# Local attention's projections by parts, its shift of rows as products, and three dense experts behind the sparse ones

**Profiler page.** One profiled execution on the slowest core, in us unless ns is written; L12 is line 12 of the kernel. 1 busy time (PEld: TensorE's weight loads), 2 busy tenths in 40 slices (PEclk: granted clock), 3 DMA queues, 4 the chain that ended last, 5 costly groups with the idle time before them and its releaser, 6 DMA issues. The chain is left out here.

```text
span 4656.3 us, 82135 instructions
## 1 busy us (share of the span) xinstructions
PE 4167.5 (90%) x30120; PEld 2818.6 (61%) x30120; DVE 3118.0 (67%) x7290; ACT 2798.2 (60%) x5661; POOL 1805.0 (39%) x1876
## 2 busy tenths in 40 slices
PE   6999999988969999999999999958999999974895
PEld 4555555546736777777777777744555555533784
DVE  6677777767757666666666666536777777757645
ACT  3666666667837676676676676624666666652421
POOL 3222222204546555555455455413322222201843
PEclk8999999999989999999999999978999999986998
DMA  6655555526020001010010101026655555502255
GB/s 149 138 110 103 108 103 107 97 33 203 1 77 24 17 27 44 8 54 17 29 42 17 45 17 37 5 54 143 123 106 110 102 106 107 92 19 67 83 169 180
DMA packets 208430, 357.46 MB, mean 77 GB/s; under 512 B 26697, under 2 KB 116940, under 8 KB 204441
## 3 DMA queue, kind: packets, MB, share of 16 engines
q1 hardware_dynamic: 200448, 341.82, 32.7%
q0 software_dynamic: 7584, 10.39, 0.6%
HBM read 257.48 MB, written 114.98 MB: 80 GB/s over the span
## 5 line engine op out<-in xcount | busy, mean ns | idle before, releaser
L728 DVE TENSOR_REDUCE xa_m_part<-xa_ring 128x1 f32<-128x512 f32 x2048 | 1319.2, 686 | 495.1 <-PE xa_ring L879 479.7
L652 ACT ACTIVATE xa_ex<-xa_sc 128x1024 f32<-128x1024 f32 x1024 | 991.5, 1022 | 116.1 <-PE xa_sc L865 100.9
L879 PE MATMUL xa_ring<-xa_ks,xa_q_base 48*128 48x512 f32 x2048 | 520.3, 499 | 166.4 <-DVE xa_m_part L728 131.8
L1059 ACT ACTIVATE lt_p<-lt_bank,lt_stat,lt_rq 128x128 f32<-128x128 f32 (+1 forms) x768 | 365.0, 479 | 344.7 <-DVE lt_stat L1029 338.9
L1046 POOL TENSOR_SCALAR lt_p<-lt_p,lt_stat 128x192 f32<-128x192 f32 x384 | 345.7, 900 | 543.0 <-DVE lt_stat L1036 540.3
L893 PE MATMUL xa_pv<-xa_ex,xa_vs 128*17 128x256 f32 x8192 | 549.0, 386 | 1.8 <-issue 1.8
L879 PEld LDWEIGHTS xa_ring<-xa_ks,xa_q_base 48*128 48x128 f32 x2048 | 202.1, 186 | 496.5 <-DVE xa_m_part L728 431.5
L865 PE MATMUL xa_sc<-xa_q_base,xa_ks 50*128 50x256 f32 x4096 | 422.8, 302 | 25.9 <-ACT xa_ex L652 3.6
L865 PEld LDWEIGHTS xa_sc<-xa_q_base,xa_ks 50*128 50x128 f32 x4096 | 347.0, 188 | 119.2 <-ACT xa_vs L639 24.6
L1791 PE MATMUL lt_bank<-lt_wqk,lt_xt 128*128 128x512 f32 x768 | 366.3, 600 | 2.1 <-ACT lt_xt L1585 1.1
L1559 POOL TENSOR_TENSOR lt_nrm<-lt_nrm,minus_half 128x16 f32<-128x16 f32 x96 | 280.8, 2925 | 128.3 <-DVE lt_nrm L1685 128.2
(11 more groups left out here) (305 smaller groups left out, 8402.7 us busy)
## 6 DMA issues: line engine op xcount, KB each, us to landing
xa_ks<-keys SPq DMA_DIRECT2D x372, 256.0 KB
keys<-xa_kp SPq DMA_DIRECT2D x128, 512.0 KB, 3.8
xa_cx<-in_ctx_t SPq DMA_DIRECT2D x64, 512.0 KB
lt_wqk<-in_lt_wqkv SPq DMA_DIRECT2D x6, 2048.0 KB
places<-in_moe_blank SPq DMA_DIRECT2D x47, 258.0 KB, 9.0
moe_xs<-places SPq DMA_DIRECT2D x47, 258.0 KB
lt_w<-in_lt_w SPq DMA_DIRECT2D x6, 1536.0 KB
xa_q_base<-xa_m_rows SPq DMA_DIRECT2D x512, 2.0 KB
```

The costliest lines, as they stand in the source:

```text
L652: act.activation(x.ex[:, n % x.NE, :, :], x.sc[n % 2][:, :, :], ACT.Exp).then_inc(*x.ex_done.one())
L728: dve.tensor_reduce(x.m_part[:, i % 2, qt, h, ch:ch + 1], x.bank(n + odd), AX.X, ALU.max).then_inc(*x.dve_out.one())
L879: pe.matmul(x.bank(n + odd), x.q_base[rows, pair, b * S + qt * P:b * S + (qt + 1) * P], x.ks[unit % x.NU][rows, pair % 4, ch * 512:(ch + 1 ...
L1059: act.activation(self.p[:, n % 5, to], s[:, at], ACT.Exp, bias=t3[:, 1, q:q + 1], scale=st.scale_of(b, h, slice(q, q + 1)) if st.scale is ...
```

**Timings so far.**

| what | before |
|---|---|
| median time | 4651.04 us |
| the profiled execution's own time | 4658.13 us |
| its span | 4656.3 us |
| TensorE busy | 4167.5 us (90%) |
| VectorE busy | 3118.0 us (67%) |
| ScalarE busy | 2798.2 us (60%) |
| GpSimd busy | 1805.0 us (39%) |

**Reference program.**

```python
def shift_tokens(t):
    a, s = jnp.split(t, 2, -1)
    s = jnp.pad(s, ((0, 0), (1, 0), (0, 0)))[:, :-1]
    return jnp.concatenate([a, s], -1)
def attn_layer(x, Wqkv, qs, ksc, Wo):
    q, k, v = jnp.split(x @ Wqkv, 3, -1)      # 256 -> 3 x 1024, 16 heads of 64
    ...                                       # l2norm, scales, rotary, windows of 64
    return out @ Wo
for i in range(6):
    x = attn_layer(shift_tokens(x), ...) + x
    x = ffn_layer(shift_tokens(x), ...) + x   # layernorm, W1, gelu gate, W2
# experts: every token picks 8 of 64, at most 256 tokens for each
g = jnp.einsum('ech,ehi->eci', buf, w_gate)
u = jnp.einsum('ech,ehi->eci', buf, w_up)
y = jnp.einsum('eci,eih->ech', jax.nn.silu(g) * u, w_down)
out = jnp.zeros((n, h), jnp.float32).at[token].add(y_slots * w_slot[:, None])
```

**Patch.** In the local stage the weights of q, k and v are loaded in six parts a layer into buffers of the feed-forward, and split there by ScalarE (high) and VectorE (low); the features are split too, and each projection is three one-pass products. The shifted half of the features is made by two products with a constant that holds an identity one column to the right of its diagonal, in place of DMAs and transposes. Only the last job's feed-forward gets its shift in that way ("roll"); the others keep their DMAs. The values and the tables have one buffer instead of two. The copy of x that is added at the end is made on ScalarE first and stored later, and fetched before the end. The ticks of all steps are new. In the experts' stage the last three dense experts run behind the sparse ones, between the sums of the eight tiles; four of these sums are done by TensorE, each finished tile is stored at once, and low parts of the early dense units move from GpSimd to VectorE.

```diff
-    TICKS, HEADS, FEATURES, SHIFT = 24, 24.14, 15.17, 82.7
+    TICKS, HEADS, FEATURES, LOW, ROLL = 24, 24.18, 16.45, 17.33, 61.35
...
-            self.wqk, self.wval = sb("wqk", [P, 2, KC, 2 * INNER]), sb("wval", [P, KC, INNER])
+            self.wp = sb("wp", [P, 2, 3, KC, INNER], F32R)
...
-            self.kt, self.v = sb("kt", [P, 2, HP, S]), sb("v", [P, 2, 2, INNER])
+            self.kt, self.v = sb("kt", [P, 2, HP, S]), sb("v", [P, 2, INNER])
...
+            if kind == "load_part":
+                on.wait_ge(*self.idle[step])
+                on.wait_ge(self.w_low, self.vacant[step])
+                for k in range(KC):
+                    sp.dma_start(self.raw(half)[k], w[:, sec, k, at]).then_inc(*self.wp_in[sec][half].one())
...
+    def raw(self, half):
+        flat = self.u[:, :, :].rearrange("p m s -> p (m s)")
+        return (flat[:, 0:512], flat[:, 512:1024]) if half == 0 else (
+            flat[:, 1024:1536], self.gl[:, :, :].rearrange("p a s -> p (a s)"))
...
+    # ScalarE
+            elif kind == "split":
+                for k, raw in enumerate(self.raw(half)):
+                    act.activation(self.wp[:, 0, sec, k, half * 512:half * 512 + 512], raw,
+                                   ACT.Copy).then_inc(*self.w_high.one())
...
+    # VectorE
+            elif kind == "x_low":
+                dve.tensor_tensor(lo, self.bank(at)[:, :].rearrange("p (k s) -> p k s", k=KC), hi.bitcast(F32),
+                                  ALU.subtract).then_inc(*self.freed(at)[0].one())
+            elif kind == "split":
+                for k, raw in enumerate(self.raw(half)):
+                    low = dve.tensor_tensor(self.wp[:, 1, sec, k, at], raw, self.wp[:, 0, sec, k, at].bitcast(F32),
+                                            ALU.subtract)
...
+    def by_parts(self, pe, bank, par, tile, sec, half):
+        for k in range(KC):
+            for xpart, wpart in PARTS:
+                mm = pe.matmul(bank[:, :], self.xt[:, par, xpart, k, tile * P:(tile + 1) * P],
+                               self.wp[:, wpart, sec, k, half * 512:half * 512 + 512],
+                               start=(m == 0), stop=(m == 3 * KC - 1))
...
-                for k in range(KC):
-                    for q in range(2):
-                        src = c.x[:, 2 * b + q, 0:P] if k == 0 else self.xs[:, par, q, :]
-                        tr = pe.transpose(bank[:, (2 * k + q) * P:(2 * k + q + 1) * P], src, c.ident[:, :])
+                for q in range(2):
+                    pe.transpose(bank[:, q * P:(q + 1) * P], c.x[:, 2 * b + q, 0:P], c.ident[:, :])
+                pe.matmul(bank[:, S:2 * S], c.x[:, 2 * b, P:D], self.next[:, :], start=True, stop=False)
+                pe.matmul(bank[:, S + P:2 * S], c.x[:, 2 * b + 1, P:D], self.next[:, 0:P], start=False,
+                          stop=True).then_inc(*self.gen_full.one())
...
+            elif kind == "roll":
+                pe.matmul(bank[:, 0:S], self.next[:, 0:P], c.x[:, 2 * b:2 * b + 2, P:D], start=True, stop=False)
+                pe.matmul(bank[:, P:S], self.next[:, P:S], c.x[:, 2 * b, P:D], start=False,
+                          stop=True).then_inc(*self.gen_full.one())
...
-DENSE = 17
+DENSE, LAST = 17, 3
...
+    ADDED_BY_PE = (4, 5, 6, 7)
...
+            if s < LATER and s >= LATER - 3 * LAST and (LATER - s) % 3 == 0:
+                self.plan.append(("parts", DENSE - (LATER - s) // 3))
+        ups, downs = ([(kind, u) for u in range(units, self.units)] for kind in ("up", "down"))
+        adds = [("add", t) for t in range(NT)]
+        self.plan += ups[:-1] + adds[:1] + ups[-1:]
+        for n, step in enumerate(downs):
+            self.plan += [step, *adds[n + 1:n + 2]]
+        self.plan += adds[len(downs) + 1:]
...
+            elif kind == "add" and n in self.ADDED_BY_PE:
+                self.fetched(on, n)
+                on.wait_ge(self.h_done, self.units)
+                for k in range(8):
+                    mm = pe.matmul(self.sum_bank(n), c.ident[:, :], self.yt(n)[:, k * D:(k + 1) * D],
+                                   start=(k == 0), stop=(k == 7))
+                mm.then_inc(*self.pe_summed.one())
```

More of the change, by code:

```diff
@@ L1397, in __init__ @@
         self.order()
-        kinds = ("features", "proj", "turn", "values", "wo", "ft", "w1", "w2")
+        kinds = ("features", "proj", "turn", "values", "wo", "roll", "ft", "w1", "w2")
         banked = [s for s in self.plan if s[0] in kinds]
         self.use = {s: n for n, s in enumerate(banked)}
+        for j in range(2, DEPTH * B):
+            assert self.use["features", *divmod(j, B)] > self.use["values", *divmod(j - 2, B), 1, 1]
+        self.split = {s[1:]: n + 1 for n, s in enumerate(s for s in self.plan if s[0] == "split")}
+        self.idle, self.splits, self.vacant = {}, {}, {}
+        after, loads, splits, held = (self.gen_full, 0), 0, 0, [0, 0]
+        for s in self.plan:
+            if s[0] == "load_part":
+                self.idle[s], loads = after, loads + 1
+                self.vacant[s], held[s[3]] = held[s[3]], self.split[s[1:]]
+            elif s[0] == "split":
+                splits += 1
+            elif s[0] == "gate":
+                assert loads == splits
+                self.splits[s], after = splits, None
+            elif s[0] == "w2" and s[3] == 1:
+                after = self.gen_full, self.use[s] + 1
     def job(self, l, b):
@@ L1407, in order @@
         put = self.plan.append
-        put(("load_front", 0))
-        for b in range(2):
-            put(("shift", 0, b))
+        put(("load_part", 0, 0, 0))
+        put(("load_part", 0, 0, 1))
+        put(("load_scl", 0))
+        put(("load_small",))
         put(("load_mask",))
-        put(("load_values", 0))
+        put(("split", 0, 0, 0))
+        put(("features", 0, 0))
+        put(("x_low", 0, 0))
         put(("tables", 0))
+        put(("split", 0, 0, 1))
+        put(("clear",))
+        for half in range(2):
+            put(("load_part", 0, 1, half))
+        put(("park",))
+        for half in range(2):
+            put(("load_part", 0, 2, half))
+        put(("load_b2", 0))
         for n in range(3):
             put(("load_back", 0, n))
-        put(("features", 0, 0))
-        put(("shift", 0, 2))
         jobs = [(l, b) for l in range(DEPTH) for b in range(B)]
@@ L1421, in order @@
             for tick, kind, *a in self.TABLE:
+                if kind == "fs" and j + 1 == len(jobs):
+                    tick, kind = self.ROLL, "roll"
                 timed.append((self.TICKS * j + tick, len(timed), (kind, l, b, *a)))
@@ L1430, in order @@
                 timed.append((self.TICKS * j + self.FEATURES, len(timed), ("features", l2, b2)))
-                if l2 == 0 and b2 + 2 < B:
-                    timed.append((self.TICKS * j + self.FEATURES, len(timed), ("shift", 0, b2 + 2)))
+                timed.append((self.TICKS * j + self.LOW, len(timed), ("x_low", l2, b2)))
+        for n, half in enumerate(self.FIRST):
+            timed.append((half, len(timed), ("split", 0, 1 + n // 2, n % 2)))
+        end = self.TICKS * (len(jobs) - 1)
+        timed.append((end + 30, len(timed), ("fetch",)))
+        for b in range(B):
+            timed.append((end + (56, 60, 64, 100)[b], len(timed), ("fetched", b)))
         heads = self.at.steps(0, [(j, h) for j in range(len(jobs)) for h in range(H)])
@@ L1474, in sp @@
         c, g, on, y = self.c, self.g, Waits(sp), self.c.x
[L1475 to L1482, removed]
@@ L1497, in sp @@
                 l, = a
[L1498 to L1501, removed]
+                on.wait_ge(self.fin, 2 * B * l)
+                sp.dma_start(self.b2[:, :], g("lt_b2")[l]).then_inc(*self.b2_in.one())
             elif kind == "load_back":
@@ L1575, in act @@
     def act(self, act):
-        on = Waits(act)
+        c, on = self.c, Waits(act)
+        for b in range(B):
+            act.activation(self.stowed_of(b), c.x[:, 2 * b:2 * b + 2, :], ACT.Copy).then_inc(*self.stowed.one())
+        act.activation(self.next[:, :], c.ident[:, 0:1].to_broadcast([P, S]), ACT.Copy,
+                       scale=0.0).then_inc(*self.zeros.one())
+        on.wait_ge(self.zeros, 1)
+        act.activation(self.next[:, 1:P + 1], c.ident[:, :], ACT.Copy).then_inc(*self.zeros.one())
         for step in self.plan:
@@ L1584, in act @@
                 on.wait_ge(self.gen_full, self.use[step] + 1)
-                act.activation(self.xt[:, par, :, :], bank[:, :].rearrange("p (k s) -> p k s", k=KC),
-                               ACT.Copy).then_inc(*free.one())
+                act.activation(self.xt[:, par, 0, :, :], bank[:, :].rearrange("p (k s) -> p k s", k=KC),
+                               ACT.Copy).then_inc(*self.x_high.one())
+            elif kind == "clear":
+                for q, rows in ((self.q_even, slice(64, 128)), (self.q_odd, slice(0, 64))):
+                    act.activation(q[rows, :, :, :].rearrange("p a h s -> p (a h s)"),
```

(102 more changed lines are left out.)

247 lines of the change are left out of this document (134 added, 113 removed), and 8 rows, old and new, of the table TABLE.

**Effect.** The edit saved 2.2% of the run time.

The changed kernel takes 4547.84 us in the median (4545.86 to 4552.97) against 4651.58 us (4646.86 to 4655.04) of the kernel before, a ratio of 0.9779 with a 95% interval of 0.9762 to 0.9796: 103.7 us less. The profiled execution's span fell from 4656.3 to 4546.8 us.

What follows compares the result with a forecast made beforehand. TensorE was taken to bound the middle of the local stage. Savings of 85 (its middle), 17 (start), 14 (end) and 22 us (experts) sum to 138, so 4651 - 138 = 4513 us, range 4472 to 4560.

Steps and rivals of the forecast that it cites:

- TensorE bounds the middle of the local stage: Middle of the local stage: TensorE busy in all 390 us of a 390 us window, ScalarE 264, VectorE 250.
- A group of six one-pass products costs 1.37 us against 1.72, 100 us in all: Local stage's q, k, v projections: six single products replace two exact ones, saving 0.35 us in each of 288 groups.
- Waits and the shift products take back 15 us: Middle of the local stage: pipeline waits and slightly longer shift products cost 15 of 100 us, leaving 85.
- 17 us at the stage's start: Local stage's start: parked copy, shifted rows and mask, behind TensorE's 32 us idle, leave the path; 17 us saved.
- 14 us at its end: Local stage's end: most of a 7.2 us DMA wait goes, seven of eight final sums move ahead; 14 us.
- 22 us in the experts: Experts' stage: six units fill TensorE's idle last 36 us, less VectorE's low parts and later weight loads; 22 us saved.
- The strongest way to end slower: Local stage: TensorE waits over 6 us in each of 24 jobs, giving about 4670 us; chance of ending slower 0.03.

**Why the prediction was right, and why two of its steps were wrong.**

The main cause of the outcome lies in the local stage, where TensorE set the pace and the change takes work from it. The stage became 56 us shorter (1787.5 to 1731.2 us), because three one-pass products replace each exact f32 product: with exact products put back alone the stage took 1806.0 us, 75 more, and the new order of steps gave part of these 75 back. In the experts' stage GpSimd held up the dense units, and the change takes work from its queue. The stage became 46 us shorter (401.8 to 356.0): 21 us because the low parts left GpSimd (with them put back on it alone the stage took 376.7), 13 us because three dense experts moved behind the sparse ones (with none behind it took 369.2), and a remainder of about 12 us. Of this remainder 8 us lie in the tail behind the sparse experts: with no dense expert there, but the sums on TensorE and the stores tile by tile, it took 40.5 us against 48.5 before. These sums and stores were not run apart. With the new local stage and the old experts the two stages took 1731.0 and 400.1 us, so the shares add up.

The forecast was 4513 us with a range of 4472 to 4560, and 4548 us were measured. Direction and range held, 104 us were gained of 138 forecast. That the time lies in the range is in part luck: had the experts given only the 22 us forecast, it would be about 4572 us, outside it. The steps of the forecast:

**TensorE bounds the middle of the local stage.** This held. The job of 71.2 us before had no idle time on TensorE, and with exact products put back alone each ordinary job rose from 68.5 to 72.2 us.

**A group of six one-pass products costs 1.37 us against 1.72, 100 us in all.** This held nearly. Products within a group start 0.224 to 0.236 us apart (0.230 in the median), and all projections of an ordinary job, with the instruction ahead of each group, fell from 21.71 to 17.68 us: 4.0 us in a job and not 4.15, or 97 us in 24 jobs. In this trace an exact product is two instructions, which start 0.429 us apart at 512 columns, 0.86 us in all.

The Trainium skill, "FP8 and Floating Point Precision", section "TensorE Precision Notes", says that a true f32 product takes four passes, high and low parts crossed. The Trainium skill, "TensorE: Matmul & The Clock Gate", section "Wait — 56ns, not 53.3ns?", gives 215.7 ns from start to start for 512 columns at the full clock. The trace agrees with both for the exact products, whose 0.86 us are four times 0.215. The one-pass products stay 8 to 20 ns above that pace. The change leaves out the product of the two low parts and pays with work on other engines.

**Waits and the shift products take back 15 us.** This is the step that failed. From the first projection to the last output projection the stage gained 25.7 us and not 85. TensorE was busy 61 us less there, but idle 35 us longer (12.5 us before, 48.0 after). By jobs, 15 ordinary ones gained 2.7 us each; the five at a layer's turn lost 9 us together where they would have gained 14; and the stretch from the first projection to the first output projection became 6 us longer. I had looked at the mean share of VectorE and ScalarE, about three quarters (66 and 71% of an ordinary job were measured), and took the rest for slack. Even with exact products the new plan is slower than the old one by about 49 us in this stretch, 10 us by the shift products and 28 by more idle time on TensorE. What was found:
- The features of a job cost 0.87 us of TensorE with the shift as products and 0.44 with transposes: 10 us in all. I had called the shift products slightly longer and gave them no figure of their own.
- At each layer's turn the splits for the next layer crowd VectorE. It made low parts for 3.6 us ahead of scaling k, and TensorE waited 2.2 us for that and shorter times around it; in three of the five turns it then ran part of the job at the lower clock level. These jobs took 72 to 75 us among others of 68.5. With the loads and splits of the later layers left out the stage was 21 us shorter and all of these jobs took 68.9 us.
- At the start, from the first projection to the first output projection, TensorE stood 21 us in place of 9, for parts of the weights and for scaled rows, and the mean granted clock was 0.88 against 0.95.
- Each ordinary job has one wait of 0.24 to 0.67 us, 8 us in all, most of it ahead of the feed-forward's first product.

What is left of the difference was not separated by any run.

That TensorE was only thinly ahead of the others also shows in another run: with one product in three left out, 131 us of TensorE's work, the stage gained only 73.

**17 us at the stage's start.** Right at the point where it was read: the first projection came 18.9 us earlier. But TensorE then waited for k's weights and for scaled rows, so that the first output projection ended only 13.0 us earlier.

**14 us at its end.** The stretch after the last output projection became 11.7 us shorter. No DMA stands between the projection and the statistics any more, and six of the eight final sums, not seven, were made ahead.

**22 us in the experts.** Wrong in its size, 46 were measured. I had read the pace of a dense unit, 4.2 us, from a place of the chain where GpSimd had finished. Before that place the chain ran through GpSimd's scatters and low parts: 64 scatters at 1.08 us and 29 low parts at 1.32 us in a stretch of 146 us, and up to that place 22 units followed each other every 5.2 us on average. I named the move of low parts to VectorE as a cost. It was the largest gain of the stage, 21 us, since VectorE had room (90 of 99 us busy afterwards, and TensorE waited 0.2 us for it in all). TensorE's idle time at the end was 48.5 us and not the 36 that I had read. The six units moved there took 25 us out of the part ahead of the sparse experts, but gave 9 back in the tail and 3 in the sparse experts, so they brought 13. As a whole the tail did not shrink (48.5 us before, 49.6 after), while the part ahead of the sparse experts did, from 146 to 99 us with both causes.

**The strongest way to end slower, over 6 us lost in each job through single buffers and borrowed ones,** did not come: no wait of TensorE for the values' buffer shows in the middle of the stage. The jobs at a layer's turn alone took 4 to 7 us more than the others.

**What to carry to other kernels.**

In a software pipeline at 100% of one engine, the microseconds taken from that engine aren't gained one for one: other engines that are busy for 65 to 75% of the time have single moments at which they are late. Look for the moment with the most new work (here the turn of a layer) and price the wait there, not the mean share.

When work moves off an engine, read in the chain of waits whether that engine sets the pace in this very stretch, and take the pace of a unit from there and not from where the chain has already left it. And where untouched stages vary by more than the effect, compare the length of the stage that the edit acts on.

**What the hardware showed that was not expected.**

The first one-pass product behind an exact f32 instruction of 128 columns takes 0.314 to 0.320 us to the next start, against 0.23 within the group, while the instruction ahead of it takes 0.028 us in place of 0.109. Behind an instruction of 256 columns it takes 0.417 us, and the instruction ahead 0.028 in place of 0.216. So a change from exact to one-pass products costs next to nothing on the whole (0.01 us a group).

Short waits can cost twice. At one layer's turn TensorE waited 2.2 us; the granted clock then fell to its lower level, before a second wait of 1.1 us had ended. Some ten products of 256 and 512 columns followed at 0.42 to 0.43 us from start to start in place of 0.216 to 0.23: another 2 us, nearly the length of the longest wait. The same wait of 2.2 us stands at all five turns. At two more of them the clock fell behind it (jobs of 72.9 us), and at two it did not, though a second wait of 0.9 us followed (jobs of 72.2 us).
